# Cross attention and a 4-bit FFN on one core: the quantised activations transposed by DMA, the FFN one tile later, and three score banks

### What is the reference?

```python
# B, L, D = 4, 1024, 512; H is the 512x512 Hadamard matrix over sqrt(512)
def xattn(Q, K):                      # K = ctx_1024
    scores = einsum('btd,bsd->bts', K, K) * tril(ones((L, L)))
    return Q + einsum('bts,bsd->btd', scores, Q)

def ffn(x, weight):
    xh = x @ H
    scale = clip(max(abs(xh), axis=-1), 1e-05) / 7
    xq = clip(round(xh / scale), -8, 7) * scale       # 4 bits
    wq = ternary(weight)                              # row scale times -1, 0, 1
    return einsum('bsi,oi->bso', xq, wq)

x = x + xattn(layernorm(x), ctx_1024)
x = x + ffn(layernorm(x), L0_ffn_weight)
```

### Which lines change?

For all tiles but the last two of the last batch, VectorE rounds `v` (SBUF) into a bf16 tile `q` in SBUF, and a transposing DMA on SyncE's queue turns `q` into `qt`. The FFN of tile i moves from the end of attention tile i + 2 to the end of attention tile i + 3. The last two tiles keep the TensorE transpose. The bank of `ps_qt` becomes a third `ps_item`; the wait of a block on its bank goes from two blocks back to three. `z` gets six buffers, `q` and `qt` two each, and the orders on ScalarE, VectorE and GpSimd follow. The core of the diff:

```diff
+BY_DMA = NT * B - 2
+RING = 6
+IB = 3
+def by_tensor(b, i):
+    return NT * b + i >= BY_DMA
...
-        ps_item = [bank(f"ps_item{i}") for i in range(2)]
+        ps_item = [bank(f"ps_item{i}") for i in range(IB)]
-        ps_qt = stack.enter_context(nc.psum_tensor("ps_qt", [P, 2 * D], BF16))
+        ps_qt = ps_item[IB - 1][:].bitcast(BF16)
...
+            def transpose_q(b, i):                      # SyncE
+                sp.wait_ge(q_done, NT * b + i + 1)
+                if NT * b + i >= 2:
+                    sp.wait_ge(ffn_done, NT * b + i - 1)
+                sp.dma_start(qt[:, i % 2, :, :], q[:, i % 2, :], transpose=True).then_inc(qt_in[i % 2], 16)
             def batch(b, last):
...
-                    if s >= 3:
-                        sp.wait_ge(y_done, NT * b + s - 2)
-                        store_y(b, s - 3)
+                    if s >= 2 and not by_tensor(b, s - 2):
+                        transpose_q(b, s - 2)
+                    if s >= 4:
+                        sp.wait_ge(y_done, NT * b + s - 3)
+                        store_y(b, s - 4)
...
             def hadamard(b, i):                         # TensorE
                 pe.wait_ge(ut_lo_done, NT * b + i + 1)
+                pe.wait_ge(v_done, NT * b + i)
...
             def ffn(b, i):
-                pe.wait_ge(qt_copied, NT * b + i + 1)
+                if by_tensor(b, i):
+                    pe.wait_ge(qt_copied, NT * b + i + 1 - BY_DMA)
+                else:
+                    pe.wait_ge(qt_in[i % 2], 16 * (NT // 2 * b + i // 2 + 1))
...
                 for i in range(5, NT):
                     attention(b, i, 0, 2)
                     transpose_u(b, i - 1)
-                    attention(b, i, 2, 2 + i)
-                    transpose_q(b, i - 2)
-                    attention(b, i, 2 + i, 3 * i + 3)
+                    attention(b, i, 2, 3 * i + 3)
                     hadamard(b, i - 1)
-                    ffn(b, i - 2)
+                    ffn(b, i - 3)
                 transpose_u(b, NT - 1)
                 if not last:
                     item(b + 1, 0)
-                    transpose_q(b, NT - 2)
                     hadamard(b, NT - 1)
+                    ffn(b, NT - 3)
                     item(b + 1, 1)
+                    item(b + 1, 2)
                     ffn(b, NT - 2)
-                    transpose_q(b, NT - 1)
-                    item(b + 1, 2)
                     item(b + 1, 3)
+                    item(b + 1, 4)
                     ffn(b, NT - 1)
-                    item(b + 1, 4)
                 else:
-                    transpose_q(b, NT - 2)
+                    ffn(b, NT - 3)
+                    transpose_last_q(b, NT - 2)
                     hadamard(b, NT - 1)
...
+            def round_q(b, i):                          # VectorE
...
+                dve.wait_ge(v_done, NT * b + i + 1)
+                if NT * b + i >= 2:
+                    dve.wait_ge(qt_in[i % 2], 16 * (NT // 2 * b + i // 2))
+                nc.vector.tensor_scalar(q[:, i % 2, :], v_low, BIAS, QPOS, ALU.subtract, ALU.min).then_inc(q_done, 1)
```

More of the change, by code:

```diff
@@ L116, in build @@
         a_lo = sb("a_lo", [P, item_base(NI)], F32R)
-        z = sb("z", [P, 4, D])
+        z = sb("z", [P, RING, D])
         u = sb("u", [P, 2, D])
@@ L124, in build @@
         v = sb("v", [P, D])
-        qt = sb("qt", [P, NC, P], BF16)
+        q = sb("q", [P, 2, D], BF16)
+        qt = sb("qt", [P, 2, NC, P], BF16)
         y = sb("y", [P, 4, D])
@@ L187, in build @@
         qt_copied = sem("qt_copied")
+        q_done = sem("q_done")
+        qt_in = [sem(f"qt_in{i}") for i in range(2)]
         q_scale_done = sem("q_scale_done")
@@ L217, in unit @@
             return c, slice(HALF * half, HALF * half + HALF)
-        first_banks = [*ps_item, ps_ut, ps_had, ps_ffn]
+        first_banks = [*ps_item[0:2], ps_ut, ps_had, ps_ffn]
         def item_parts(b, k):
@@ L225, in item_parts @@
             at_start = isinstance(b, int) and b == 0 and k < EARLY
-            ps = first_banks[k] if at_start else ps_item[k % 2]
+            ps = first_banks[k] if at_start else ps_item[k % IB]
             return ps[:, 0:end - first], a_hi[:, cols], a_lo[:, cols]
@@ L234, in build @@
         v_low = v[:].bitcast(BF16)[:, 0:2 * D:2]
-        wt_banks = [ps_qt[:], ps_ffn[:].bitcast(BF16)]
+        wt_banks = [ps_qt, ps_ffn[:].bitcast(BF16)]
         block = stack.enter_context(nc.Block())
@@ L263, in batch @@
                         load_x(b + 1, s)
-                    if s >= 3:
-                        sp.wait_ge(y_done, NT * b + s - 2)
-                        store_y(b, s - 3)
+                    if s >= 2 and not by_tensor(b, s - 2):
[3 more added lines that the diff above has]
+                        store_y(b, s - 4)
+                sp.wait_ge(y_done, NT * b + NT - 1)
+                store_y(b, NT - 2)
                 if last:
@@ L298, in item @@
                     pe.wait_ge(kt_lo_done[1], NC * b + NC)
[L299 to L303, removed]
+                if not at_start or k > EARLY:
+                    pe.wait_ge(item_lo, {EARLY + 1: 1, EARLY + 2: 2}.get(k, k - IB + 1) if at_start else NI * b + k - IB + 1)
+                if at_start and k == NI - 1:
+                    pe.wait_ge(wt_copied, 1)
                 steps = [(c, l, r) for l, r in ((kt_hi, kt_hi), (kt_hi, kt_lo), (kt_lo, kt_hi)) for c in range(NC)]
@@ L360, in hadamard, with transpose_last_q @@
                 last.then_inc(had_done, 1)
-            def transpose_q(b, i):
+            def transpose_last_q(b, i):
                 pe.wait_ge(v_done, NT * b + i + 1)
@@ L368, in ffn @@
             def ffn(b, i):
-                pe.wait_ge(qt_copied, NT * b + i + 1)
+                if by_tensor(b, i):
+                    pe.wait_ge(qt_copied, NT * b + i + 1 - BY_DMA)
+                else:
+                    pe.wait_ge(qt_in[i % 2], 16 * (NT // 2 * b + i // 2 + 1))
                 pe.wait_ge(y_scaled, NT * b + i)
                 for c in range(NC):
-                    last = nc.tensor.matmul(ps_ffn[:], qt[:, c, :], w_t[:, c, :], start=(c == 0), stop=(c == NC - 1))
+                    last = nc.tensor.matmul(ps_ffn[:], qt[:, i % 2, c, :], w_t[:, c, :], start=(c == 0), stop=(c == NC - 1))
                 last.then_inc(ffn_done, 1)
@@ L384, in weight_transposes @@
                 pe.wait_ge(w_tern_done, NC)
-                pe.wait_ge(qt_copied, 1)
+                pe.wait_ge(item_lo, NI - IB)
                 for c in range(NC):
@@ L412, in batch @@
                 item(b, 9)
-                attention(b, 2, 0, 3)
-                transpose_q(b, 0)
-                attention(b, 2, 3, 9)
+                attention(b, 2, 0, 9)
                 if first:
@@ L420, in batch @@
                     weight_transposes()
-                else:
-                    ffn(b, 0)
                 for i in range(3, 5):
-                    transpose_u(b, i - 1)
-                    item(b, i + 7)
+                    if i == 3:
+                        item(b, i + 7)
+                        transpose_u(b, i - 1)
+                    else:
+                        transpose_u(b, i - 1)
+                        item(b, i + 7)
+                    attention(b, i, 0, 3 * i + 3)
+                    hadamard(b, i - 1)
                     if first and i == 3:
                         pe.wait_ge(wt_copied, 2)
-                        ffn(b, 0)
-                    attention(b, i, 0, i + 1)
-                    transpose_q(b, i - 2)
-                    attention(b, i, i + 1, 3 * i + 3)
-                    hadamard(b, i - 1)
-                    ffn(b, i - 2)
+                    ffn(b, i - 3)
                 for i in range(5, NT):
@@ L447, in batch @@
                     item(b + 1, 0)
-                    transpose_q(b, NT - 2)
                     hadamard(b, NT - 1)
+                    ffn(b, NT - 3)
                     item(b + 1, 1)
+                    item(b + 1, 2)
                     ffn(b, NT - 2)
-                    transpose_q(b, NT - 1)
-                    item(b + 1, 2)
                     item(b + 1, 3)
+                    item(b + 1, 4)
                     ffn(b, NT - 1)
-                    item(b + 1, 4)
                 else:
-                    transpose_q(b, NT - 2)
+                    ffn(b, NT - 3)
+                    transpose_last_q(b, NT - 2)
                     hadamard(b, NT - 1)
                     ffn(b, NT - 2)
-                    transpose_q(b, NT - 1)
+                    transpose_last_q(b, NT - 1)
                     ffn(b, NT - 1)
@@ L497, in keep_z @@
                 act.wait_ge(att_done, NT * b + i + 1)
-                if not (isinstance(b, int) and b == 0 and i < 4):
-                    act.wait_ge(y_done, NT * b + i - 3)
-                nc.scalar.activation(z[:, i % 4, :], ps_att[i % 2][:], ACT.Identity, bias=mv[:, i, 0:1]).then_inc(z_done, 1)
+                if NT * b + i >= RING:
```

(71 more changed lines are left out.)

### Where does the old version spend its time?

One profiled execution on the slowest core, in us unless ns is written; L12 is line 12 of the kernel. 1 busy time (PEld: TensorE's weight loads), 2 busy tenths in 40 slices (PEclk: granted clock), 3 DMA queues, 4 the chain that ended last, 5 costly groups with the idle time before them and its releaser, 6 DMA issues.

```text
span 306.2 us, 4912 instructions
## 1 busy us (share of the span) xinstructions
PE 290.8 (95%) x1672; PEld 237.1 (77%) x1672; DVE 211.2 (69%) x476; ACT 156.9 (51%) x293; POOL 176.9 (58%) x371
## 2 busy tenths in 40 slices
PE   3999899999999999999999999999999999999973
PEld 3888777777868888877878888877886888877760
DVE  2987879855666688776476588866576669766454
ACT  4567776644444365565344456564443445654331
POOL 0687867877696044877776313887767604533223
PEclk9999999999999999999999999999999999999997
DMA  7992002211014800232102920211201000010002
GB/s 233 383 386 89 35 3 69 69 71 69 34 69 143 306 2 0 77 117 84 36 34 72 312 100 0 71 69 70 71 34 70 36 0 2 15 55 36 34 34 104
DMA packets 14857, 26.73 MB, mean 87 GB/s; under 512 B 1648, under 2 KB 2032, under 8 KB 14832
## 3 DMA queue, kind: packets, MB, share of 16 engines
q1 hardware_dynamic: 14400, 26.02, 24.4%
q10 hardware_dynamic: 432, 0.39, 0.4%
HBM read 18.02 MB, written 8.39 MB: 86 GB/s over the span
## 4 chain that ended last, share of the span: by engine, by line
PE 87%; POOL 4%; DVE 3%; ACT 2%; issue 2%; DMA 1%
PE ps_att L338 32%; PE ps_item L306 27%; PE ps_ffn L372 9%; PE ps_had L357 5%; PE ps_ut L348 4%; PE ps_had L358 4%; PE ps_qt L365 2%; POOL w_below L919 2%; DMA kt_raw<-ctx_dram 1%; PE ps_had L306 1%; PE ps_item L316 1%; ACT a_hi L488 1%; PE ps_item L323 1%; PE ps_item L321 1%; DVE a_lo L655 1%
## 5 line engine op out<-in xcount | busy, mean ns | idle before, releaser
L338 PE MATMUL ps_att<-x_hi,a_hi 128*128 128x512 f32 x144 | 59.7, 415 | 0.0
L338 PE MATMUL ps_att<-x_hi,a_lo 128*128 128x512 f32 x144 | 58.3, 405 | 0.0
L338 PE MATMUL ps_att<-x_lo,a_hi 128*128 128x512 f32 x144 | 57.4, 398 | 0.0
L488 ACT ACTIVATE a_hi<-ps_item,rstd 128x512 fp32r<-128x512 f32 (+3 forms) x45 | 26.3, 584 | 52.0 <-DVE ps_item L648 36.9
L513 ACT ACTIVATE v<-ps_had,round_up,h_inv 128x512 f32<-128x512 f32 x31 | 24.2, 780 | 47.3 <-DVE h_inv L698 47.3
L901 POOL TENSOR_SCALAR floor_sq<-z_sq 128x1 f32<-128x1 f32 x32 | 7.9, 248 | 67.4 <-ACT junk L504 67.2
L678 DVE SCALAR_TENSOR_TENSOR u<-ps_att,mv,z 128x256 f32<-128x256 f32 x32 | 15.4, 482 | 41.5 <-ACT z L500 41.1
L909 POOL TENSOR_TENSOR y<-y,z 128x512 f32<-128x512 f32 x31 | 39.8, 1283 | 5.0 <-DVE y L714 5.0
L306 PE MATMUL ps_item<-kt_hi 128*128 128x512 f32 (+3 forms) x172 | 40.2, 355 | 1.9 <-DVE a_lo L655 1.9
L655 DVE SCALAR_TENSOR_TENSOR a_lo<-ps_item,rstd,a_hi 128x512 fp32r<-128x512 f32 (+3 forms) x45 | 27.8, 618 | 19.7 <-ACT a_hi L488 19.3
L500 ACT ACTIVATE z<-ps_att,mv 128x512 f32<-128x512 f32 x32 | 22.0, 688 | 31.2 <-PE ps_att L338 30.9
(11 more groups left out here) (104 smaller groups left out, 590.4 us busy)
## 6 DMA issues: line engine op xcount, KB each, us to landing
kt_raw<-ctx_dram SPq DMA_DIRECT2D x32, 256.0 KB, 5.9
out_dram<-y SPq DMA_DIRECT2D x32, 256.0 KB, 2.0
x_raw<-x_dram SPq DMA_DIRECT2D x31, 256.0 KB, 4.6
w_raw<-weight_dram SPq DMA_DIRECT2D x4, 256.0 KB, 7.1
x_raw<-x_dram ACTq DMA_DIRECT2D x1, 256.0 KB, 3.8
mask<-mask_dram ACTq DMA_DIRECT2D x1, 64.0 KB, 4.9
ident<-ident_dram ACTq DMA_DIRECT2D x1, 64.0 KB, 5.3
had<-had_dram SPq DMA_DIRECT2D x1, 64.0 KB, 6.8
```

The source lines that it names most:

```text
L338: last = nc.tensor.matmul(ps_att[i % 2][:], l[:, at:at + P], r[:, j, :], start=(n == 0), stop=(n == 3 * i + 2))
L488: nc.scalar.activation(hi, ps, ACT.Copy, scale=rstd[:, j:j + 1]).then_inc(item_hi, 1)
```

### How fast was the old version?

| what | value |
| --- | --- |
| time, median of 3 runs (lowest to highest) | 309.21 us (308.41 to 309.46) |
| the profiled execution's own time | 307.99 us |
| its span | 306.2 us |
| mean granted TensorE clock | 0.994 of full speed |
| TensorE matmul busy | 290.8 us, 95% of the span |
| VectorE busy | 211.2 us, 69% |
| GpSimd busy | 176.9 us, 58% |
| ScalarE busy | 156.9 us, 51% |
| chain that ended last, TensorE's share | 87% |

### Faster or slower?

Change in run time: -3.7%.

The changed kernel takes 297.60 us (median of four runs, 297.30 to 297.82) against 309.05 us before (308.41 to 309.46): a ratio of 0.9631, with a 95% interval of 0.9610 to 0.9651. It is faster by 11.5 us. The forecast was 300.0 us, in a range of 295.5 to 306.0.

A forecast was written before the change was run, and what follows sets the result against it. TensorE, 95% busy, was taken to bound the kernel. Savings of 9.0 (transposes), 1.5 (third bank) and 0.7 us (tail) make 11.2; 309.2 - 11.2 + 2 for waits = 300.0 us, between 295.5 and 306.0.

The forecast's parts named there:

- 30 sets of four transposes: TensorE's stream: removing the transposes of the quantised tile saves 0.30 us a set, about 9.0 us for thirty.
- The third score bank: Score blocks at L306: a third bank takes away most of TensorE's 1.9 us wait for a bank, say 1.5 us.
- the 2 us that I gave back: Three batch boundaries and short first tiles of a batch: 2 us added to the time for waits there.
- My own estimate: Three batch boundaries, where hiding the transposing DMA is tightest: 2 to 3 us to spare beyond a 2 us landing.
- The tail: End of the kernel: tile 5's FFN moves into a hole the last transposes wait in anyway, worth perhaps 0.7 us.

### Why was the prediction right in direction and low in size?

**The main cause is the one that was named: 30 sets of four transposes left TensorE, which sets the time.** I had sized them at 0.30 us each from the gaps between matmul starts, 9.0 us in all. With the transposes put back into the stream of the changed kernel, and everything else left changed, it took 306.64 us instead of 297.60: 9.0 us, or 8.4 us by the spans of the two traces. With two score banks and a fitting order on VectorE, 298.77 us, against 307.57 us with the transposes in and two banks (and the order not refitted), it is 8.8 us. That the 9.0 us agree to the digit is in part luck: with the transposes put back, TensorE waited 1.1 us in four places for `v`, while two other waits were 0.9 us shorter, and in attention tiles 4 to 7 of the last three batches a set added 0.29 to 0.38 us.

**The third score bank was put at 1.5 us, most of the 1.9 us that TensorE waited for a bank, and gave about 1.** With the transposes in the stream it was worth 0.9 us (307.57 to 306.64 us). Part of the wait had gone already with two banks, once the late FFN and the new orders on ScalarE, VectorE and GpSimd were in: at each batch boundary the score block that needs the bank then started 1.04 us behind the start of the FFN ahead of it, and with three banks 0.68 us, a difference that the list of waits does not count as idle time. Without the transposes the bank was worth 4.1 us by a plain undoing (301.71 against 297.60 us), but 2.9 us of that came from the changed order, which has VectorE round tile 7 before it adds the diagonal of the second score block; swapped, two banks took 298.77 us, 1.2 us more than three (0.8 us by the traces' spans). The third bank thus also pays for an order that would have cost 2.9 us with two.

**The step that failed is the 2 us that I gave back for waits of the FFN on the transposing DMA.** No such wait exists in the changed kernel. The DMA landed 2.4 us after its issue in the median; tile 7 had 2.2 us to spare at the first two batch boundaries, and 1.1 us at the third, where the landing took 3.5 us (the trace does not show why). With every transposing DMA issued twice the kernel took 297.67 us, and only one weight load waited, for 0.23 us. My own estimate had 2 to 3 us to spare beyond the landing; a term for waits then had no row behind it.

**The tail was put too high.** I expected the FFN of tile 5, which moves behind the last transpose of `u`, to fill a hole there and save 0.7 us. The timeline of the tail, first before, then after (start, duration, idle before):

```profile
292.98 0.28 PE L357 MATMUL ps_had<-had_r,ut_hi 128*128 128x256 f32 x1
...
293.93 1.04 PE L372 MATMUL ps_ffn<-w_t,qt 128*128 128x512 bf16 x4
294.80 0.60 PE L348 MATMUL ps_ut<-ident,u 128*128 128x128 f32 x4
...
296.76 0.40 PE L365 MATMUL ps_qt<-ident_b,v 128*128 128x128 bf16 x4 [1.36 <-ACT v L513]
```

```profile
282.08 0.28 PE L381 MATMUL ps_had<-had_r,ut_hi 128*128 128x256 f32 x1
...
283.89 0.60 PE L371 MATMUL ps_ut<-ident,u 128*128 128x128 f32 x4
...
284.86 0.75 DVE L746 SCALAR_TENSOR_TENSOR y<-ps_ffn,q_scale,w_row 128x512 f32<-128x512 f32 x1
...
285.76 1.02 PE L399 MATMUL ps_ffn<-w_t,qt 128*128 128x512 bf16 x4 [1.26 <-DVE y L746]
...
286.62 0.39 PE L389 MATMUL ps_item<-ident_b,v 128*128 128x128 bf16 x4
```

The FFN of tile 5 itself waits 1.26 us, until VectorE has read tile 4's FFN out of the only FFN bank, and the next transposes stand behind it: from the transposes of `u` to those of `v` it is 2.73 us instead of 1.96. From tile 6's Hadamard matmuls to the end of the span it is 13.9 us (282.08 to 296.0) instead of 13.2 (292.98 to 306.2). But this stretch now holds four FFNs, of tiles 4 to 7, where it held three, and the stream ahead of it holds one less. An FFN between two other groups takes 0.87 us (293.93 to 294.80), so the hole swallowed only about 0.2 us of it, by this count. No run undid it.

**What the sum left out is the worth of the orders.** With transposes and two banks back, the late FFN and the new orders alone made 307.57 of 309.08 us, a gain of 1.5 us (interval of the ratio 0.9942 to 0.9971; 0.6 us by the spans of the two traces). The wait of 0.65 us on a bank at each boundary, 1.9 us in total before, shrank in that run, in spite of its two banks, to the delay of about 0.36 us told above; 1.1 us of waits of the transposes for `v` are new in it. Which of the moves brings the gain, no run has told apart.

The measured gain adds up along one path of runs: 1.5 us for orders and late FFN, the tail included (309.08 to 307.57), 0.9 us for the bank (to 306.64), 9.0 us for the transposes (to 297.60), 11.5 us in all. The sum of the prediction was 9.0 + 1.5 + 0.7 - 2.0 = 9.2 us; its biggest term held, and the rest was 2.3 us too low, mostly for the 2 us of waits that did not come. That bank and tail, 2.2 us in the sum, nearly match the 2.4 us of bank, orders and late FFN is luck: each was too high, and the orders, which the sum had at nothing, made up for it.

### What carries over to other kernels?

On an engine that is busy throughout, size a group of instructions by what it adds between the starts of its neighbours, not by its duration. A DMA that replaced such work cost TensorE nothing here, because its consumer came later than its landing: count the spare time from the trace, tile by tile and with the slowest landing (3.5 us at one boundary where the median was 2.4), and give nothing back where there is some. Undoing one part of a change can bill that part for another one: here the third bank looked worth 4.1 us until VectorE's order was fitted to two. When an instruction moves across the edge of a stretch, count it before comparing that stretch's length in two traces.

### What did the runs show of the hardware?

Four transposes of 128x128 in bf16 are 0.40 us long on the timeline but added 0.30 us to a dense stream, as the mean of 30 sets (306.64 against 297.60 us).

A transposing DMA of 128 KB landed 2.4 us after issue (median; the slowest of 30 took 4.0), a plain store of 256 KB after 2.0 us, and it held SyncE's queue for 1.20 us against 0.35 us for the store (medians). The DMA packets went from 14,857 to 31,176, some 540 for each transpose, and the x loads still landed in 3.6 us (4.6 before). The packets of the DMA queue that carries nearly all of them took 24.4% of a span of 306.2 us on the 16 DMA engines before and 33.4% of 296.0 us after, so a transposing DMA kept all 16 busy for about 0.8 us, by an estimate from these shares (0.7 us from the 40.3% of the run with every transpose issued twice); the 26.02 MB before come to about 0.75 us for each 256 KB. The Trainium skill, Advanced Engine Details and Errata, X-Bar Transpose (TRN2), says that transposing DMAs are as fast as regular ones; for transfers of this size the traces do not agree: half the bytes took 0.4 us longer to land than in a store, and about as long on the DMA engines. A plain copy of 128 KB within SBUF is in no run.

VectorE's rounding from SBUF to SBUF takes 0.42 us, but over 1.1 us at each of the three batch boundaries. The timeline of the changed kernel:

```profile
80.14 0.42 DVE L730 TENSOR_SCALAR q<-v 128x512 bf16<-128x512 bf16 x1
...
84.44 1.31 POOL L921 TENSOR_TENSOR kt_lo<-kt_raw,kt_hi 128x512 fp32r<-128x512 f32 x1
84.88 1.14 DVE L730 TENSOR_SCALAR q<-v 128x512 bf16<-128x512 bf16 x1
...
86.05 1.20 SPq L272 DMA_TRANSPOSE qt<-q  x1
...
90.69 1.04 PE L399 MATMUL ps_ffn<-w_t,qt 128*128 128x512 bf16 x4
```

The long one starts while GpSimd is inside an instruction of 1.31 us and ends at 86.02, 0.27 us after GpSimd's end; at the other two boundaries it is the same pair. The copy from PSUM that it replaced took 412 to 426 ns in all 32 cases, also where it started inside an addition of 1.26 us on GpSimd (first two rows below, from the trace of before). GpSimd is held up too: its small `floor_sq` took 0.19 us in all 6 cases before in which it started within a copy from PSUM, and 0.43 us in all 8 after in which it started within a rounding (last two rows).

```profile
300.31 1.26 POOL L909 TENSOR_TENSOR y<-y,z 128x512 f32<-128x512 f32 x1 [0.69 <-DVE y L714]
300.63 0.42 DVE L706 TENSOR_SCALAR qt<-ps_qt 128x512 bf16<-128x512 bf16 x1 [0.27 <-PE ps_qt L365]
```

```profile
65.35 0.42 DVE L730 TENSOR_SCALAR q<-v 128x512 bf16<-128x512 bf16 x1
65.38 0.43 POOL L935 TENSOR_SCALAR floor_sq<-z_sq 128x1 f32<-128x1 f32 x1 [0.80 <-ACT junk L526]
```

The Trainium skill, SBUF — State Buffer, SBUF: two separate sides, says that some VectorE instructions share a pair of SBUF ports with GpSimd under an exclusive lock and that the later one waits; the trace agrees, with 0.7 us lost each time. It is not exact: the long rounding ends 0.27 us after GpSimd's record, less than the 0.42 us that it takes alone, and seven roundings that start within the last 0.15 us of a GpSimd instruction take 0.42 to 0.43 us, so GpSimd's records seem to end a little late.

The last two rows of the changed kernel's boundary give the spare time of the FFN there: issued at 86.05, landed 2.4 us later at about 88.45, read from 90.69 on. At the third boundary the DMA was issued at 224.02, landed 3.5 us later at about 227.5, and was read from 228.62 on.
